# Bias attention: when the next head's tables are requested, and how the weighing groups are placed on TensorE

### What does this kernel compute?

```python
qkv = jnp.einsum('bhwc,cd->bhwd', x, w_qkv)
q, k, v = ...            # each (B, 4 heads, L = 4096, 32)
pos = relative_position_bias(pos_q, pos_emb_h, pos_emb_w).reshape(B, nh, L, L)
scores = jnp.einsum('bnqd,bnkd->bnqk', q, k) * scale + pos
attn = jax.nn.softmax(scores, axis=-1)
out = jnp.einsum('bnqk,bnkd->bnqd', attn, v)
```

### What was edited?

There are two parts. The first: `load_tables` is split into five pieces; piece `j` is requested in block `j` of a head (0 to 4) and stands behind `copy_rows`, where before all ten requests stood in block 1, ahead of `copy_rows`. The second: a weighing group with an even number is no longer issued three tiles behind its own last tile, but together with the odd group behind it, so that two groups follow each other; the last group of a block (number 10) stays alone. For this the buffers of exponentials go from 9 to 12 and those of the sums from 3 to 4.

```diff
-    SLOTS, SUM_SLOTS, LAG = 9, 3, 3
+    SLOTS, SUM_SLOTS, LAG = 12, 4, 3
+    PIECES = 5
...
-            def load_tables(it):
+            def load_tables(it, piece):
...
-                if it >= 2:
-                    sp.wait_ge(scored, (it - 1) * NTB * KT)
-                    sp.wait_ge(weighed, weighed_at((it - 1) * NTB - 1, GATHERED - 1))
-                if it >= 1:
-                    sp.wait_ge(filled, it * 2 * NTB)
-                for first, part in ((0, 0), (D, 0), (SIDE, 1), (SIDE + D, 1)):
-                    sp.dma_start(f(qc[first:first + D, :]), q_parts[part, rows, tokens]).then_inc(qc_in, 16)
-                for dst, src in ((qm[0:D, k, :], q_parts[0]), (qm[D:2 * D, k, :], q_parts[1]),
-                                 (km[0:D, k, :], k_parts[0]), (km[D:2 * D, k, :], k_parts[0]), (k2[0:D, k, :], k_parts[1])):
-                    sp.dma_start(f(dst), src[rows, tokens]).then_inc(tables_in, 16)
-                sp.dma_start(vv[:, k, :, :], v_heads[it].rearrange("p (k d) -> p k d", d=D)).then_inc(tables_in, 16)
+                if piece == 0:
+                    if it >= 2:
+                        sp.wait_ge(scored, (it - 1) * NTB * KT)
+                        sp.wait_ge(weighed, weighed_at((it - 1) * NTB - 1, GATHERED - 1))
+                    if it >= 1:
+                        sp.wait_ge(filled, it * 2 * NTB)
+                if piece < 2:
+                    for first in (piece * SIDE, piece * SIDE + D):
+                        sp.dma_start(f(qc[first:first + D, :]), q_parts[piece, rows, tokens]).then_inc(qc_in, 16)
+                tables = ((qm[0:D, k, :], q_parts[0]), (qm[D:2 * D, k, :], q_parts[1]),
+                          (km[0:D, k, :], k_parts[0]), (km[D:2 * D, k, :], k_parts[0]), (k2[0:D, k, :], k_parts[1]))
+                dst, src = tables[piece]
+                sp.dma_start(f(dst), src[rows, tokens]).then_inc(tables_in, 16)
+                if piece == PIECES - 1:
+                    sp.dma_start(vv[:, k, :, :], v_heads[it].rearrange("p (k d) -> p k d", d=D)).then_inc(tables_in, 16)
...
-            load_tables(0)
+            for piece in range(PIECES):
+                load_tables(0, piece)
...
-                if j == 1 and it + 1 < ITS:
-                    load_tables(it + 1)
                 if row + 1 < ROWS:
                     copy_rows(row + 1)
+                if j < PIECES and it + 1 < ITS:
+                    load_tables(it + 1, j)
...
                 for n in range(GATHERED):
-                    if tiles_of(n)[-1] + LAG == i:
+                    closing = min(n | 1, GATHERED - 1)
+                    if tiles_of(closing)[-1] + LAG == i:
                         weigh(row, n)
```

### Where does the old version spend its time?

How to read it: one execution, slowest core, us unless ns; L and a number is a source line. 1 busy time by engine, 2 the same in 40 slices (tenths; PEclk the granted TensorE clock), 3 DMA queues, 4 the chain that set the end, 5 groups by cost and what they waited for, 6 DMA issues and landing times. The chain is left out here.

```text
span 8867.2 us, 126518 instructions
## 1 busy us (share of the span) xinstructions
PE 7995.2 (90%) x42744; PEld 5897.8 (67%) x42744; DVE 6578.0 (74%) x7389; ACT 4699.9 (53%) x12692; POOL 6099.3 (69%) x3153
## 2 busy tenths in 40 slices
PE   6999999999999677999999999968999998888798
PEld 3445445445454336888888888835868778888775
DVE  5666666666565667999999999966867638999634
ACT  3445445445454346777777777713656614454304
POOL 2666666666666247999999999901868807999505
PEclk7999999999999777999999999978999989898888
DMA  5221221221211455444434444452000010000000
GB/s 162 51 51 29 54 49 31 52 51 29 54 29 31 171 194 182 110 105 107 105 106 107 109 104 107 100 233 81 25 24 22 22 45 20 1 1 1 21 9 20
DMA packets 495354, 622.21 MB, mean 70 GB/s; under 512 B 275016, under 2 KB 303056, under 8 KB 486288
## 3 DMA queue, kind: packets, MB, share of 16 engines
q1 hardware_dynamic: 494736, 614.47, 25.2%
HBM read 373.34 MB, written 173.81 MB: 62 GB/s over the span
## 5 line engine op out<-in xcount | busy, mean ns | idle before, releaser
L1652 POOL TENSOR_TENSOR m_c_h<-m_h,m_c 128x2048 f32<-128x2048 f32 x520 | 2340.9, 4577 | 46.5 <-DVE m_h L1639 46.5
L1639 DVE TENSOR_TENSOR_SCAN m_h<-m_decay,m_ps_x 128x1024 f32<-128x1024 f32 x1040 | 2271.3, 2262 | 92.6 <-issue 65.8
L969 DVE TENSOR_REDUCE l_max_by_row<-l_ps_all 128x8 f32<-128x512 f32 x2048 | 1390.0, 689 | 880.8 <-PE l_ps_all L772 875.3
L1552 PE MATMUL m_ps_y<-m_c_h,m_ident 128*128 128x256 f32 x8320 | 1979.8, 381 | 2.1 <-POOL m_c_h L1652 2.1
L901 ACT ACTIVATE l_probs<-l_ps_all 128x512 f32<-128x512 f32 x2048 | 1207.8, 597 | 1243.1 <-PE l_ps_all L804 1162.6
L1552 PEld LDWEIGHTS m_ps_y<-m_c_h,m_ident 128*128 128x128 f32 x8320 | 1509.7, 190 | 175.7 <-POOL m_c_h L1652 4.6
L956 POOL TENSOR_TENSOR l_probs_added<-l_probs 128x512 f32<-128x512 f32 x704 | 917.2, 1303 | 662.8 <-ACT l_probs L901 652.9
L2666 POOL TENSOR_TENSOR s_late<-s_late,s_products 128x1024 f32<-128x1024 f32 x352 | 857.8, 2478 | 318.5 <-ACT s_products L2648 318.5
L956 POOL TENSOR_TENSOR l_probs_added<-l_probs_added,l_probs 128x512 f32<-128x512 f32 x640 | 821.9, 1284 | 346.6 <-ACT l_probs L901 331.7
L2206 POOL TENSOR_TENSOR l_probs_low<-l_probs,l_probs_high 128x512 fp32r<-128x512 f32 x512 | 663.6, 1302 | 561.4 <-ACT l_probs_high L2189 546.7
L1576 ACT ACTIVATE m_b_diagonals<-m_steps,m_b_rows 128x32 fp32r<-128x32 f32 x4160 | 967.0, 306 | 3.1 <-DMA m_b_rows<-b_t 2.9
(11 more groups left out here) (386 smaller groups left out, 12540.2 us busy)
## 6 DMA issues: line engine op xcount, KB each, us to landing
m_delta_u<-du_t SPq DMA_DIRECT2D x1040, 128.0 KB, 3.6
m_c<-c_windows SPq DMA_DIRECT2D x130, 512.0 KB, 4.3
l_q_and_row_bias<-bias_and_low_column_bias SPq DMA_DIRECT2D x64, 512.0 KB, 5.1
du_t<-m_delta_u_high SPq DMA_DIRECT2D x128, 256.0 KB, 3.0
du_t<-m_delta_u_low SPq DMA_DIRECT2D x128, 256.0 KB, 3.0
ys<-m_y SPq DMA_DIRECT2D x256, 126.0 KB, 4.8
m_direction<-ys SPq DMA_DIRECT2D x12, 2048.0 KB, 13.6
l_q_parts<-q_parts SPq DMA_DIRECT2D x32, 512.0 KB, 9.1
```

Source lines behind the costliest of these rows:

```text
L969: dve.tensor_reduce(dst, ps[:, MAX0 + u % 2, :].rearrange("p (x y) -> p x y", y=SIDE), AX.X, ALU.max).then_inc(max_taken, 1)
L1552: ins = pe.matmul(y_ps[:, group % 2, 0:DIRS * SPAN].rearrange("p (d t) -> p d t", d=DIRS), ident[:, :], ch[:, group % CH, :, n, :], start= ...
L1639: dve.tensor_tensor_scan(h[:, u % H, :], decay[:, pair % 2, ct, k % 2, :, :].rearrange("p n t -> p (n t)"), x_ps[:, u % X, :], 0.0, ALU.mu ...
L1652: pool.tensor_tensor(ch[:, group % CH, 2 * pair % DIRS:2 * pair % DIRS + 2, :, :].rearrange("p d n t -> p d (n t)"), h[:, 2 * pair % H:2 * ...
```

### What were the times without the change?

| what | value |
|---|---|
| median of three runs | 8872.92 us (8867.76 to 8877.17) |
| profiled execution, its own time | 8869.04 us |
| span of that execution | 8867.2 us |
| PE busy, whole span | 7995.2 us (90%) |
| DVE busy, whole span | 6578.0 us (74%) |
| POOL busy, whole span | 6099.3 us (69%) |
| ACT busy, whole span | 4699.9 us (53%) |
| L661 requests (row bias), 32 KB each | 512, landing after 2.0 us in the median |
| L639, L642, L643 requests (tables), 512 KB each | ten a head |

### Faster or slower?

Run time went down by 1.5%.

| | before | after |
|---|---|---|
| median, us | 8875.02 (4 runs) | 8736.53 (4 runs; 8728.01 to 8748.24) |
| ratio | | 0.9846, 95% interval 0.9829 to 0.9863 |
| span of the profiled execution, us | 8867.2 | 8742.6 |
| a plain block of the bias attention, us | 38.91 | 38.79 |
| the block in which the row bias landed late, us | 58.0 in the median of seven | none |

The program became 138.5 us faster, 1.5%. That is inside the range (8635 to 8740) but close to its slow end, and 63 us slower than the forecast of 8674. The gain is clear of the noise, but it is less than the 2% at which the chances tell "faster" (0.97) from "same" (0.02), so by them it is the unlikely "same".

The account below looks back on a forecast made before the run. TensorE was taken to bound the bias attention, busy 49.72 of 50 us in an undisturbed stretch. 8873 - 134 (table requests) - 90 (paired groups) + 25 (new waits) = 8674 us, range 8635 to 8740.

Parts of the forecast that it names:

- The table requests: Bias attention, once a head: row bias no longer queues behind ten 512 KB requests; seven stalls of 19 us, 134 us saved.
- The saving of a pair of weighing groups: TensorE, bias attention: second group of a pair pays only its waves; 0.28 us saved, five pairs a block, 64 blocks: 90 us.
- The allowance for new waits: Six-tile runs between pairs: some TensorE waits on VectorE or ScalarE, estimated at 0.4 us a block, 25 us added.

### Why was the prediction right in direction and 63 us too fast?

The main cause of the gain is the split of the next head's table requests. Before, once a head, the row bias of the next block was requested behind ten table requests of 512 KB and landed up to 22.3 us after its request (2.0 in the median), and seven blocks took some 58 us instead of 38.9; with the tables in five pieces behind it, it lands within 3.7 us, and no block is held up. The seven blocks were 138 us longer than a plain one in all, and the whole change gave 138.5 us. With the split alone the kernel took 8736 us, as with both parts; with the paired groups alone it took 8862 against 8867 us before, no difference. Inside the stage the rest cancels: 48 plain blocks gave 0.12 us each (38.91 to 38.79), the blocks with the next head's bias matmuls lost 1.0 us a head, and the start gained 2 us. So the measured 8737 us is in the forecast range only because the range reached almost as far as the split alone would give; for the pairing it is no confirmation.

**The table requests: right, 134 us forecast, 138 us found.** The instructions missing from two windows, the low clock on restart included, gave 19 us a head; the blocks themselves were 18.7 to 22.2 us longer. The forecast named both that the pieces stand behind the row bias and that they are small, but it looked only at the next row bias as what they could hold up. With all the requests in one lot behind the row bias the kernel took 8829 us: the stall moved from the row bias to the softmax sums of the next block, whose 2 KB then landed late, and cost 13.1 us a head. So the order alone brought the loss of seven heads from 138 down to 92 us, and the small pieces took away the rest. Whether it is needed at all once the pieces are small was not run.

**The saving of a pair of weighing groups: right for the pair, but one loss was left out.** Forecast was 0.28 us saved in each of five pairs a block, from two waves of 0.46 us (a wave is one of the two passes of the group's four matmuls); the waves came at 0.43 us, and the pair saves 0.34, 1.7 us a block. The matmuls that fold the sums, in the same 32-column form, lost the group in front of them by the pairing and now cost 1.17 instead of 0.84 us. That leaves 1.4 us a block, which is what was forecast, by two errors that cancel: luck.

**The allowance for new waits: the step that failed.** It took 0.4 us a block, 25 us in all, for waits of TensorE in runs of six tiles, from the mean pace of VectorE (0.65 us a maximum against 0.70 us a tile). The runs showed 1.3 us a block from one wait alone. So the paired order gave 0.12 us a block instead of the 1.0 forecast, and over the whole stage, start and bias blocks included, about 1 us instead of 65: that is nearly all of the 63 us by which the forecast was off. The 0.65 us was misread as well: it is the mean of all of VectorE's instructions in a window, and a maximum takes 0.69 us (mean of 2048). Even so the pace was not the limit: with the wait removed VectorE made six maxima in 4.18 us without a gap. One instruction was. At tile 23 VectorE makes the low part of the row bias between two maxima. Before, a weighing group ran on TensorE at that time and covered most of it; with the groups paired, tile 23 lies in the middle of a run of six tiles, the two banks of the maxima fill, and TensorE waited 1.3 us in a block (in all 77.1 us in 79 waits on the maxima, before 10.8 in 27).

**What made that instruction long.** Its place was the smaller part. It subtracts two operands in SBUF and took 1.68 us, while a subtraction of the same shape with one operand in PSUM took 0.68 us. It began 0.16 us after a sum of GpSimd (1.29 us long), and the next sum of GpSimd took 1.53 us. With one operand taken from PSUM, at the same tile, and a comparison in place of the subtraction (which leaves out the low part), it took 0.67 us, a plain block 37.80 instead of 38.79 us, and the kernel 8675 us. Moved to tile 21 unchanged it took 0.68 us, a plain block 37.42 us, and the kernel 8654 us. So 1.0 us was the collision with GpSimd and 0.4 us the place. The time fits too: in 55 blocks the subtraction began 0.16 to 0.17 us after GpSimd's sum and took 1.7 us; in seven it began 0.6 us after it, with less of the sum left, and took 1.2 to 1.3.

The Trainium skill, "SBUF — State Buffer", section "Who interferes with whom", states it so: "A DVE instruction with two SBUF inputs contends with a GpSimd instruction that reads SBUF"; by the issue order, the second one waits. The trace agrees on both sides: VectorE, second at tile 23, waited 1.0 us, and at tile 21, where VectorE was first (2462.43), GpSimd's sum from 2462.66 took 1.60 instead of 1.29 us.

With that instruction at tile 21 the pairs bring 38.70 - 37.42 = 1.28 us a block over single groups, more than the 1.0 us forecast, and the kernel is below the forecast: 8654 against 8674 us. That agrees within 0.1 us with what was measured piece by piece: 1.7 us from five pairs, less 0.33 for the fold.

**The blocks with the bias matmuls.** The 1.0 us a head that they lost fell in the first of the two. There the wait at tile 23 came too, and another wait of TensorE for the maxima grew: from 1.20 to 2.00 us between two starts, 1.5 of it idle. In four of the seven heads this block took 43.98 us instead of 43.55. In the other three it took 45.6, because the granted clock fell to its lower level behind that wait: in one of them it was 0.61 from 746 to 748 us and 0.53 from 748 to 750, and a wave of a weighing group took 0.85 us instead of 0.43. In the four, and in all seven of the kernel before, it stayed at 1.00. What decides between the two stays open.

### What carries over to other kernels?

When work is grouped differently on the engine that ends last, list for each other engine which single long instruction was hidden under which gap, not only its mean pace; here one subtraction of 1.68 us ate the saving of five pairs. Such instructions with a fixed place then have to be moved along with the gaps. List also what stood behind the moved work in the same form of the array: here the fold lost its neighbour, and with it one of the five savings. And a large transfer on a shared queue has to be small enough to be done before the next small one that something waits for: moving it behind one of them only finds the next.

### What did the runs show of the hardware that was not expected?

- VectorE's subtraction of two SBUF operands, 64x512, took 0.68 us alone, 1.66 to 1.68 us when a sum of GpSimd had begun 0.16 us before it, and 1.2 to 1.3 us when it had begun 0.6 us before; GpSimd's sum of 128x512 took 1.29 us alone and 1.53 to 1.60 us beside it. With one operand in PSUM it took 0.67 us.
- A write of 2 KB behind 5 MB on the same queue held up the next step by 18.7 to 19.2 us instead of 1.1 to 3.0 us.
- A second weighing group, in the same 32-column form directly behind the first, cost TensorE 0.86 us instead of 1.20; the two fold matmuls of the same form cost 0.84 us behind a group and 1.17 us alone.
- After a wait of 1.5 us inside a busy stretch TensorE's granted clock stayed at 1.00 in four heads and fell to 0.50 for about 3 us in three, in the same kernel at the same place.
